# Layer 0 of a graph network sums x in two float32r halves, and POOL's transfer writes the counts to DRAM as bf16

## The diff under test

Layer 0's x is split into two float32r parts (VectorE makes the high part by a multiplication with 4097, POOL the low part by a subtraction), with two columns of ones: 258 columns. The counts are copied out of PSUM as float32r, into two buffers that are now outside the ring. POOL issues the store of a slice in place of SyncE and the transfer converts float32 to bf16, in pieces of 1029 elements (6 for each partition). One of VectorE's two additions for each slice goes, and ScalarE's copy of the sums is 130 columns wide, not 257. The one-hot buffers move to the storage of `hs`, and the clearing of `oh` from VectorE's preparation to POOL, after the last store.

```diff
-YW = 386
-
-Dense = namedtuple("Dense", "code hot adj count low blank sum kept node add")
+YW = 258
+
+Dense = namedtuple("Dense", "code hot adj count low blank sum kept node add clear")
...
+    PIECE = next(n for n in range(2048, 0, -1) if NB * SL % n == 0)
...
+        halves0 = ExitStack()
+        xhl = sb("xhl", [P, NB, YW], FR, c=halves0)
+        at0 = sb("at0", [P, 2, NB * SL], FR, c=halves0)
+        halves0.close()
...
-            e.memset(oh[:, :, :], 0.0).then_inc(s_prep_v, 1)
...
+            e.wait_ge(s_x, 16)
             for c in range(NCB + 1):
                 if c < NCB:
-                    b, u = x_part(c)
-                    e.wait_ge(s_xhi, c + 1)
+                    b = x_part(c)
+                    u = over0[:, c % 2, 0:(b.stop - b.start) * P].rearrange("p (b f) -> p b f", f=P)
                     if c >= 2:
-                        e.wait_ge(s_xlo, c - 1)
-                    e.tensor_tensor(u, xs[:, b, :], ysp[:, b, 0:128], ALU.subtract).then_inc(s_xrest, 1)
+                        e.wait_ge(s_xhi, 2 * c - 1)
+                    e.scalar_tensor_tensor(out=u, in0=xs[:, b, :], scalar=SPLIT, in1=xs[:, b, :], op0=ALU.mult,
+                                           op1=ALU.subtract).then_inc(s_xhi, 1)
                 if c:
-                    b, u = x_part(c - 1)
-                    e.wait_ge(s_xmid, c)
-                    e.tensor_tensor(ysp[:, b, 256:384], u, ysp[:, b, 128:256], ALU.subtract).then_inc(s_xlo, 1)
+                    b = x_part(c - 1)
+                    u = over0[:, (c - 1) % 2, 0:(b.stop - b.start) * P].rearrange("p (b f) -> p b f", f=P)
+                    e.wait_ge(s_xhi, max(1, 2 * c - 2))
+                    e.scalar_tensor_tensor(out=xhl[:, b, 0:128], in0=xs[:, b, :], scalar=SPLIT, in1=u, op0=ALU.mult,
+                                           op1=ALU.subtract).then_inc(s_xhi, 1)
...
-            e.wait_ge(s_x, 16)
-            for c in range(NCB + 1):
-                if c < NCB:
-                    b, u = x_part(c)
-                    e.activation(ysp[:, b, 0:128], xs[:, b, :], ACT.Copy).then_inc(s_xhi, 1)
-                if c:
-                    b, u = x_part(c - 1)
-                    e.wait_ge(s_xrest, c)
-                    e.activation(ysp[:, b, 128:256], u, ACT.Copy).then_inc(s_xmid, 1)
...
-            halves = ring[:, :].bitcast(BF)
-            at = [0]
-
-            def columns(n):
-
-                at[0] = -(-at[0] // 32) * 32 + n
-                return halves[:, at[0] - n:at[0]]
-
-            at[0] = NB * YW
-            at0 = columns(NB * SL)
-            hotU = columns(NU * P).rearrange("p (n c) -> p n c", n=NU)
-            hotV = columns(NU * 352).rearrange("p (n c) -> p n c", n=NU)
+            hbf = hflat.bitcast(BF)
+            hotU = hbf[:, 0:NU * P].rearrange("p (n c) -> p n c", n=NU)
+            hotV = hbf[:, NU * P:NU * (P + 352)].rearrange("p (n c) -> p n c", n=NU)
             ADJ = bank[1], bank[4], bank[5]
-            AT = tuple(t.rearrange("p (b c) -> p b c", c=SL) for t in (at0, at1[:, :]))
+            AT = tuple(at0[:, i, :].rearrange("p (b c) -> p b c", c=SL) for i in range(2))
...
-            def thirds_kept(e, d, s, w):
+            def halves_kept(e, d, s):
 
                 e.wait_ge(d.sum, s + 1)
                 if s >= ND:
                     e.wait_ge(d.add, B1[s - ND] + 1)
-                e.activation(held[0:SL, s % ND, 0:w - 128], SUM[s % 2][0:SL, 128:w], ACT.Copy).then_inc(d.low, 1)
-
-            def thirds_added(e, d, s):
-                h = held[0:SL, s % ND, :]
+                e.activation(held[0:SL, s % ND, 128:YW], SUM[s % 2][0:SL, 128:YW], ACT.Copy).then_inc(d.low, 1)
+
+            def halves_added(e, d, s):
+                h = held[0:SL, s % ND, 128:256]
                 e.wait_ge(d.low, s + 1)
-                e.tensor_tensor(h[:, 128:256], h[:, 0:128], h[:, 128:256], ALU.add).then_inc(d.kept, 1)
-                e.wait_ge(d.kept, 2 * s + 1)
-                e.tensor_tensor(h[:, 128:256], SUM[s % 2][0:SL, 0:128], h[:, 128:256], ALU.add).then_inc(d.kept, 1)
+                e.tensor_tensor(h, SUM[s % 2][0:SL, 0:128], h, ALU.add).then_inc(d.kept, 1)
...
-                            e.wait_ge(d.kept, 2 * (g - 1))
+                            e.wait_ge(d.kept, g - 1)
                     for h in range(NB * i // GT, NB * (i + 1) // GT):
-                        m = e.matmul(SUM[g % 2][0:SL, 0:w], AT[g % 2][:, h, :], ysp[:, h, 0:w], start=h == 0,
+                        if g == 0 and h % CB == 0:
+                            e.wait_ge(s_xlo, h // CB + 1)
+                        m = e.matmul(SUM[g % 2][0:SL, 0:YW], AT[g % 2][:, h, :], xhl[:, h, :], start=h == 0,
                                      stop=h == NB - 1)
...
-            def sync0(e):
+            def pool0(e):
+
+                for c in range(NCB):
+                    b = x_part(c)
+                    e.tensor_tensor(xhl[:, b, 128:256], xs[:, b, :], xhl[:, b, 0:128].bitcast(F32), ALU.subtract).then_inc(
+                        s_xlo, 1)
                 for s in range(NS):
                     e.wait_ge(d0.count, END[s] + 1)
                     if s == NS - 1 and END[s] - GT * s + 1 < GT:
                         e.wait_ge(d0.blank, 1)
-                    e.dma_start(atab[s * P:(s + 1) * P, :], AT[s % 2].rearrange("p b c -> p (b c)")).then_inc(
+                    e.dma_start(atab[s * P:(s + 1) * P, :].rearrange("p (k c) -> p k c", c=PIECE),
+                                at0[:, s % 2, :].bitcast(F32).rearrange("p (k c) -> p k c", c=PIECE)).then_inc(
                         s_store0[s % 2], 16)
+                e.wait_ge(d0.sum, NS)
+                for p in range(2):
+                    e.wait_ge(s_store0[p], 16 * len(range(p, NS, 2)))
+                e.memset(oh[:, :, :], 0.0).then_inc(d0.clear, 1)
...
-                e.memset(ysp[:, :, 384:386], 1.0).then_inc(s_ones0, 1)
+                e.wait_ge(s_prep_v, 31)
+                e.memset(xhl[:, :, 256:YW].bitcast(F32), 1.0).then_inc(s_ones0, 1)
...
+                e.wait_ge(d0.clear, 1)
...
-                block.gpsimd(lambda e: [f(e) for f in (pool1, pool2, pool3)])
-                block.sync(lambda e: [f(e) for f in (sync0, sync1, sync2, sync3)])
+                block.gpsimd(lambda e: [f(e) for f in (pool0, pool1, pool2, pool3)])
+                block.sync(lambda e: [f(e) for f in (sync1, sync2, sync3)])
```

More of the change, by code:

```diff
@@ L220, in build @@
         s_src, s_idx, s_w, s_x = (sem(f"s_{n}") for n in ("src", "idx", "w", "x"))
-        s_xhi, s_xrest, s_xmid, s_xlo = (sem(f"s_x{n}") for n in ("hi", "rest", "mid", "lo"))
+        s_xhi, s_xlo = (sem(f"s_x{n}") for n in ("hi", "lo"))
         s_prep_v, s_prep_t, s_prep_a = (sem(f"s_prep_{n}") for n in "vta")
@@ L235, in build @@
         span = sb("span", [P, 4, NTP], c=pre)
-        rest = sb("rest", [P, 2, CB * P], c=pre)
+        over0 = sb("over0", [P, 2, CB * P], c=pre)
         tmp = sb("tmp", [P, NT], c=pre)
@@ L244, in build @@
         d_cur, d_nxt, d_head = (hflat[:, i * NT:(i + 1) * NT].bitcast(I32) for i in range(3))
-        ysp = ring[:, :].bitcast(BF)[:, 0:NB * YW].rearrange("p (b f) -> p b f", f=YW)
         def x_part(c):
-            b = slice(CB * c, min(CB * c + CB, NB))
-            return b, rest[:, c % 2, 0:(b.stop - b.start) * P].rearrange("p (b f) -> p b f", f=P)
+            return slice(CB * c, min(CB * c + CB, NB))
         WEIGHTS = [
@@ L323, in prep_vector @@
             e.memset(slot[:, :], -1.0).then_inc(s_prep_v, 1)
-            e.memset(oh[:, :, :], 0.0).then_inc(s_prep_v, 1)
             e.wait_ge(s_idx, 96)
-            e.wait_ge(s_prep_v, 2)
+            e.wait_ge(s_prep_v, 1)
             e.tensor_tensor(slot[:, 0:NT], d_cur, d_head, ALU.subtract).then_inc(s_prep_v, 1)
@@ L332, in prep_vector @@
             e.tensor_tensor(span[:, 2, :], ends[:, 1, :], ends[:, 0, :], ALU.subtract).then_inc(s_prep_v, 1)
-            e.wait_ge(s_prep_v, 5)
+            e.wait_ge(s_prep_v, 4)
             e.tensor_tensor(span[:, 1, :], span[:, 3, :], ends[:, 3, :], ALU.subtract).then_inc(s_prep_v, 1)
-            e.wait_ge(s_prep_v, 7)
+            e.wait_ge(s_prep_v, 6)
             e.tensor_reduce(flag[:, 0:1], span[:, 0, :], AX.X, ALU.min).then_inc(s_prep_v, 1)
@@ L339, in prep_vector @@
             e.tensor_tensor(tmp[:, :], d_nxt, d_cur, ALU.subtract).then_inc(s_prep_v, 1)
+            e.wait_ge(s_prep_v, 10)
+            e.tensor_reduce(flag[:, 2:3], tmp[:, :], AX.X, ALU.min).then_inc(s_prep_v, 1)
             e.wait_ge(s_prep_v, 11)
-            e.tensor_reduce(flag[:, 2:3], tmp[:, :], AX.X, ALU.min).then_inc(s_prep_v, 1)
+            e.tensor_tensor(tmp[:, 0:NT - 1], d_cur[:, 1:NT], d_cur[:, 0:NT - 1], ALU.subtract).then_inc(s_prep_v, 1)
             e.wait_ge(s_prep_v, 12)
-            e.tensor_tensor(tmp[:, 0:NT - 1], d_cur[:, 1:NT], d_cur[:, 0:NT - 1], ALU.subtract).then_inc(s_prep_v, 1)
+            e.tensor_reduce(flag[:, 3:4], tmp[:, 0:NT - 1], AX.X, ALU.min).then_inc(s_prep_v, 1)
```

(41 more changed lines are left out.)

## What the kernel has to compute

```python
agg = jax.ops.segment_sum(x[src], dst, num_segments=n)
deg = jnp.maximum(jax.ops.segment_sum(ones, dst, num_segments=n), 1.0)[:, None]
x1 = x @ w_self.T + b_self + (agg / deg) @ w_neigh.T + b_neigh
x = layernorm(x + x1)
```

## The kernel as it stood

| what | value |
|---|---|
| median of 3 runs | 6141.37 us |
| the profiled execution, its own time | 6136.27 us |
| its span in the profile | 6130.6 us |
| TensorE, VectorE, ScalarE, POOL busy | 80%, 44%, 35%, 51% of the span |
| first and last adjacency matmul (L658) of layer 0 | 45.2 us, 1229.3 us |
| sum matmuls of layer 0 (L672) | 4410 |
| granted TensorE clock from 200 to 1200 us | 1.00 |

### One profiled run, no edit

The page is one execution under the profiler, slowest core; times in us unless marked ns, Lnnn a source line. Parts: engine busy times, 40 slices in busy tenths (PEclk is TensorE's granted clock), DMA queues, the critical chain, the costliest instruction groups (busy, mean ns, idle before and its releaser), DMA issues.

```text
span 6130.6 us, 77062 instructions
## 1 busy us (share of the span) xinstructions
PE 4923.5 (80%) x25981; PEld 3853.1 (63%) x25981; DVE 2727.0 (44%) x10136; ACT 2123.5 (35%) x4022; POOL 3107.6 (51%) x3244
## 2 busy tenths in 40 slices
PE   7999999989999999999999999944454454554544
PEld 5777777757777777777776899944444444443443
DVE  7777777723333333333333544433343443443444
ACT  6777777722222222222222455511111111111112
POOL 0000000057777777777774000057777777777775
PEclk9999999999999999999999999966777777776777
DMA  3332232367777777777764677722222222222221
GB/s 143 128 130 121 120 130 120 126 190 208 208 206 209 205 209 201 204 205 203 206 202 145 210 234 234 236 65 55 55 55 54 55 56 55 55 55 55 55 55 44
DMA packets 479269, 842.72 MB, mean 137 GB/s; under 512 B 73876, under 2 KB 301764, under 8 KB 467364
## 3 DMA queue, kind: packets, MB, share of 16 engines
q1 hardware_dynamic: 335812, 507.60, 25.3%
q0 software_dynamic: 128960, 320.44, 20.6%
q10 hardware_dynamic: 14112, 9.74, 0.5%
HBM read 682.31 MB, written 155.18 MB: 137 GB/s over the span
## 4 chain that ended last, share of the span: by engine, by line
PE 64%; POOL 19%; issue 8%; DVE 4%; DMA 2%; ACT 2%; ACTq 0%; POOLq 0%; DVEq 0%
POOL ring L524 19%; PE bank L974 16%; PE bank L961 11%; PE bank L672 10%; PE bank L1140 9%; PE bank L658 4%; PE bank L570 3%; DMA ring<-htab,src 2%; PE bank L1414 1%; PE bank L1450 1%; PE bank L1443 1%; PE bank L901 1%; PE bank L1421 1%; PE bank L757 1%; PE bank L898 1%
## 5 line engine op out<-in xcount | busy, mean ns | idle before, releaser
L524 POOL DMA_INDIRECT ring<-ptab,src x1612 | 1525.0, 946 | 1784.0 <-DMA ptab<-pO 1259.7
L524 POOL DMA_INDIRECT ring<-htab,src x1612 | 1573.9, 976 | 505.4 <-issue 473.9
L974 PE MATMUL bank<-ring,oh 128*126 128x384 f32 x3224 | 1218.2, 489 | 0.0
L930 DVE TENSOR_TENSOR ring<-bank,ring 128x512 f32<-128x512 f32 x806 | 552.1, 690 | 1397.5 <-PE bank L961 1125.1
L944 ACT ACTIVATE ring<-ring 128x1024 f32<-128x1024 f32 x403 | 425.5, 1056 | 1231.7 <-DVE ring L930 1231.7
L961 PE MATMUL bank<-w1e,ea 128*128 128x256 f32 x3224 | 833.7, 381 | 15.5 <-DVE ring L930 8.5
L961 PEld LDWEIGHTS bank<-w1e,ea 128*128 128x128 f32 x3224 | 614.1, 191 | 279.3 <-DVE ring L930 19.6
L1406 PE MATMUL bank<-ident,pk 128*72 128x128 f32 x90 | 38.4, 427 | 867.3 <-ACT pk L1368 867.3
L974 PEld LDWEIGHTS bank<-ring,oh 128*126 128x126 f32 x3224 | 590.0, 188 | 218.3
L1450 PE MATMUL bank<-ring,oh 128*126 128x132 f32 x3224 | 579.6, 314 | 172.4 <-DVE ring L1345 169.9
L1450 PEld LDWEIGHTS bank<-ring,oh 128*126 128x126 f32 x3224 | 490.4, 215 | 253.9 <-DVE ring L1345 230.8
(11 more groups left out here) (260 smaller groups left out, 5985.7 us busy)
## 6 DMA issues: line engine op xcount, KB each, us to landing
ring<-ea_r SPq DMA_DIRECT2D x403, 256.0 KB, 4.2
ea<-ea_t SPq DMA_DIRECT2D x403, 256.0 KB, 3.2
adjb<-atab SPq DMA_DIRECT2D x180, 535.5 KB, 4.6
atab<-ring SPq DMA_DIRECT2D x45, 1543.5 KB, 5.3
atab<-at SPq DMA_DIRECT2D x45, 1543.5 KB, 5.3
adjb<-atab SPq DMA_DIRECT2D x90, 472.5 KB, 4.1
ring<-ptab,src POOLq DMA_INDIRECT x1612, 3.6
ring<-htab,src POOLq DMA_INDIRECT x1612, 2.6
```

Of the source, the lines that this page charges most:

```text
L524: return e.indirect_dma_start(o, None, table, bass.IndirectOffsetOnAxis(ap=src[:, t:t + 1], axis=0))
L930: e.tensor_tensor(group1(gi, m % 2), MLP[m % 3][:, :].rearrange("p (g f) -> p g f", g=2), group1(gi, m % 2), ALU.add).then_inc(s_edge, 1)
L974: e.matmul(SUM[s % 2][0:SL, 0:384], slots_of(s, i), rv1[:, t // G % NR1, t % G, :], start=i == 0, stop=t == END[s]).then_inc(s_sum1, 1)
```

## Expected

TensorE was taken to bound layer 0. Shorter sum matmuls were to save 4410 x 0.044 = about 195 us, less 10 to 15 us for imperfect overlap and the start: likeliest 5960 us, range 5925 to 6100.

## On the chip

New time over old: 0.9751, so faster.

The changed kernel takes 5990.41 us (median of 4 runs, 5988.78 to 5993.23), where the kernel before took 6140.78 us on the same chips: a ratio of 0.9751, 95% interval 0.9739 to 0.9763, 150.4 us less. The profiled execution took 5991.14 us, its span is 5986.0 us.

A forecast was written before the change was run, and what follows sets the result against it.

The forecast's parts named there:

- The main cause: the sum matmul got shorter on the engine that set most of the pace: Layer 0 on TensorE: each of 4410 sum matmuls falls from 0.163 to 0.119 us, about 195 us in all.
- The store lands within a slice: Layer 0, POOL's converting store: 8 to 11 us, tight but partly overlapped, within a slice of 11.0 us.
- I take off 10 to 15 us for imperfect overlap and the start.: Layer 0: 10 to 15 us of the expected 195 us gain is lost to imperfect overlap and the start.
- The adjacency matmul (0.15 us) stays: Layer 0 on TensorE: the adjacency matmul keeps its 0.15 us.
- the chain runs through TensorE without a gap: Layer 0: TensorE is the limit, busy for 969.82 of 1000 us, while VectorE and ScalarE are at 73%.
- TensorE stays the limit, with about a tenth in hand: Layer 0, slice of 11.0 us: ScalarE needs 9.7 us, VectorE 9.6, both a little less afterwards, so TensorE still limits.
- ScalarE's 540 ns evacuation should cost the same into float32r.: Layer 0, ScalarE's copy of the counts out of PSUM: still 540 ns when written as float32r.

## Afterwards

### Why the prediction was right, and where its sum was not

The change cuts the matmuls that add up neighbour features, 4410 of them, from 385 bf16 to 258 float32r columns. The prediction was 5960 us, in a range of 5925 to 6100. Measured were 5990.4 us, 150.4 us below the kernel before, where 181 had been forecast.

**The main cause: the sum matmul got shorter on the engine that set most of the pace. Right.** The step was: each of the 4410 matmuls falls from 0.163 to 0.119 us, about 195 us together, and nothing else takes over. Three of them took 0.49 us in the chain of waits and take 0.36 us now. When the changed kernel's matmuls were widened to 386 columns and nothing else was undone, it took 6189.5 us, more than before the change: all of the gain hangs on the columns. The 0.119 us was read from layer 2, whose float32r matmuls have 256 columns, and came out at 0.12.

**The store lands within a slice. Right.** It was put at 8 to 11 us against a slice of 11.0 and took 9.6 us against a slice of 11.4 (1016.7 us for 89); ScalarE waited 4.7 us for it in the whole run. With the same bytes stored by SyncE without conversion (5.3 us) the ratio to the kernel before was 0.9758 in place of 0.9751. The page "DMA: Bandwidth & Descriptors" of the Trainium skill, section "Anatomy of one DMA — SWDGE (gpsimd) path", puts a transfer at about 2.0 us plus its bytes at 436 GB/s. As an estimate from that page, 2 x 1543.5 KB at the float32 side give 9.2 us, and 1543.5 KB give 5.6 us. POOL's store took 9.6 us, which fits the larger side of the converting transfer; that its 768 pieces or POOL's issue made it longer was not tested apart.

**"I take off 10 to 15 us for imperfect overlap and the start." This term was too small.** 195 us were expected from the matmuls and 150 arrived, so that 45 us should have stood here: 11 us at the start and 33 us inside the layer, which from first to last store became 161.5 us shorter.

- The start, 10.8 us: the first store is issued at 64.3 us, not 53.5. POOL makes the low half of x in eight subtractions of 1.67 us and a short one, 13.5 us in all, while VectorE begins its one-hot matrices, and eight of VectorE's first operations take 1.4 to 1.8 us each in place of 0.17 to 0.31. With the subtractions given to VectorE, they had their usual length, but VectorE began them 7.2 us later, and the first store came at 61.1 us. So the delay is the low half being made right before the first tiles; leaving it to POOL costs 3 us more than VectorE would need for it. The page "SBUF — State Buffer" of the Trainium skill, section "Who interferes with whom", says of VectorE's two-port modes and GpSimd: "Whoever issues first gets the shared pair for the whole instruction; the other fully blocks". The trace agrees in that the first held-up operation ended at 44.62 us, when POOL's first subtraction did (44.58 us), and that the short ones between (0.16 and 0.17 us) started just where one subtraction ended and the next began.
- "The adjacency matmul (0.15 us) stays": it does not. It takes 0.160 us after a float32r matmul and took 0.147 us before the change. 1612 x 0.013 = 21 us at most, as not all of them lie in the chain. With the sums of two tiles issued together, two adjacency matmuls in a row took 0.31 us, so only the first of a pair was slow.
- Waits for ScalarE and VectorE, 12 us or more, what is left of the 33. That the chain runs through TensorE without a gap was a misreading: in the kernel before, it already left TensorE at the ends of its slices, for about 175 of 1178 us, and now it does for about 290 of 1017 us. "TensorE stays the limit, with about a tenth in hand" compared busy times, 9.7 us of ScalarE's and 9.6 of VectorE's against a slice of 11.0. But between tiles the engines wait for each other in turn, over three PSUM banks and four one-hot buffers, and at the end of a slice the chain goes through ScalarE's copy of the sums and VectorE's addition. How much of that hangs on ScalarE: with a copy of 325 ns in place of 488 and nothing changed for TensorE, the layer took 20.9 us less. That is what the copy's length costs now, and not what it costs more than before. And when the matmuls were widened to 386 columns, about 50 us of such waits were hidden again (4410 x 0.055 = 243 us of matmuls lengthened the layer by 193 us).

Against these stand small gains that the sum did not count, ScalarE's shorter copies and the addition that VectorE no longer makes (0.29 us in the chain at most ends of a slice). They were not tested one by one, so how the 33 us divide stays open.

**"ScalarE's 540 ns evacuation should cost the same into float32r." Wrong, to the kernel's advantage:** it takes 488 ns. What that is worth was not isolated. The nearest run is the kernel before with 257 bf16 columns: its sum matmul is shorter still (0.11 us), but its copy takes about 547 ns, and it keeps the wider copy of the sums and both additions. Its layer takes 1012.6 us from first to last store, hardly less than the 1016.7 us of the changed kernel. TensorE alone would have brought it to 5903 us; it took 5974.5.

### What to carry to other kernels

When one engine is shortened, the others' busy share does not tell how much of it arrives. Here TensorE was to keep a tenth in hand, and yet a sixth of the expected gain (33 of 195 us) did not arrive inside the layer. Before pricing such a change, add up over the whole stage how much of the chain lies on the engine, and look at the ends of a slice, where a result goes through all of them. A matmul's price in a new data type is best read from a stage of the same kernel that already runs it, but its neighbours' price has to be looked at too. And work moved to an idle POOL is not free where VectorE is on the critical path at that moment.

### What the runs showed of the hardware

- A float32r matmul took about 10 ns more than a bf16 one of the same width: 0.12 us at 258 columns and 0.175 at 386, where bf16 took 0.11 at 257 and 0.163 at 385, in stretches with a granted clock of 1.00. The bf16 matmul behind it also takes 13 ns more (0.160 after 0.147 us).
- ScalarE copies 343 float32 elements for each partition from PSUM in 488 ns into float32r and in 540 ns into bf16, in the same order of writes (7 elements, stride 126 elements). The two also write to different buffers; the kernel before took 540 ns into either of its two.
- VectorE's and POOL's operations took turns at the start: an operation of 0.17 us by itself lasted 1.4 to 1.5 us beside a subtraction of 1.67 us on POOL, and two that started between two subtractions kept their 0.16 and 0.17 us.
- POOL's issue of a converting store of 768 pieces took 0.55 us beside a VectorE at 79%; its one-hot compares did not get longer (308 ns after 305).
